# Reordering the attention loop into even steps, with self q and k refilled by quarters

## The diff under test

The order of the loop's body is new on every engine. It has eight steps, each with one cross pair; the self units stand one in a step, but for two transposed score units in step 4 and two products in step 6. The self scores 5, 6 and 7 of a batch move into the next iteration, and the shifts are transposed, copied and placed in two halves instead of one. Self q and k are refilled in four quarters instead of two halves. O2T and the shift rows get tiles of their own, and the copies of x and z that wait for the self output are written to held tiles and moved by two DMAs of SP's queue. The number of scores, exponentials and products is unchanged. In the diff, the body of PE is shown in its new order alone (the old one is in the listing above); the bodies of ACT and DVE follow the same order and are left out.

```diff
         tf = sa("affine_T", [P, KD, S])
-        O2T = tf
+        O2T = sa("O2T", [P, KD, S])
...
+        zh, xh = sa("z_held", [P, TT, D]), sa("x_held", [P, TT, D])
...
-        my = OY[:, 1, :]
+        my = sa("shift_rows", [P, S])
...
-        DENSE = [("P3bT", -3), ("v01", 0), ("T0", 1), ("v11", 0), ("logits", -3), ("T1", 1), ("q0", 1), ("P2T", -1),
-                 ("YT0", -2), ("P2q", -1), ("P2k", -1), ("q1", 1), ("YT1", -2), ("k0", 1), ("YT2", -2), ("ranks", -3),
-                 ("k1", 1), ("v00", 1), ("YT3", -2), ("P2v", -1), ("q2", 1), ("P3aT", -2), ("P3am", -2), ("k2", 1),
-                 ("v10", 1), ("q3", 1), ("k3", 1), ("XOm", 0)]
+        DENSE = [("P3bT", -3), ("v01", 0), ("v11", 0), ("logits", -3), ("T0", 1), ("T1", 1), ("q0", 1), ("P2T", -1),
+                 ("k0", 1), ("P2q", -1), ("YT0", -2), ("P2k", -1), ("q1", 1), ("YT1", -2), ("v00", 1), ("v10", 1),
+                 ("k1", 1), ("ranks", -3), ("q2", 1), ("k2", 1), ("YT2", -2), ("q3", 1), ("k3", 1), ("YT3", -2),
+                 ("P2v", -1), ("P3aT", -2), ("XOm", 0), ("P3am", -2)]
         HI_JOBS = ("T0", "T1", "P2q", "P2k")
         dbank = {job: n % 2 for n, (job, _) in enumerate(DENSE)}
-        HEAD = ("T0", "T1", "q0", "k0", "q1", "k1", "v00", "q2", "k2", "v10", "q3", "k3")
+        HEAD = ("T0", "T1", "q0", "k0", "q2", "q1", "v10", "k1", "k2", "q3", "v00", "k3")
         D_USE = [Uses(DENSE[k::2], [job for job in HEAD if dbank[job] == k]) for k in range(2)]
         D_HI = [Uses([u for u in DENSE[k::2] if u[0] in HI_JOBS]) for k in range(2)]
-        ST_USE = Uses([("X0", 0), ("Y0", -2), ("X1", 0), ("Y1", -2), ("Y2", -2), ("X2", 0), ("Y3", -2), ("Y4", -2),
-                       ("X3", 0), ("Y5", -2), ("Y6", -2), ("X4", 0), ("Y7", -2), ("X5", 0), ("X6", 0), ("X7", 0)])
-        SCORES = [("negy", -2), ("X2", 0), ("X3", 0), ("X4", 0), ("X5", 0), ("X6", 0), ("Y0", -1), ("X7", 0), ("Y1", -1),
-                  ("Y2", -1), ("Y3", -1), ("Y4", -1), ("X0", 1), ("Y5", -1), ("X1", 1), ("Y6", -1), ("Y7", -1)]
+        ST_USE = Uses([("X0", 0), ("Y0", -2), ("X1", 0), ("Y1", -2), ("X2", 0), ("Y2", -2), ("X3", 0), ("Y3", -2),
+                       ("X4", 0), ("Y4", -2), ("Y5", -2), ("X5", 0), ("Y6", -2), ("X6", 0), ("Y7", -2), ("X7", 0)])
+        SCORES = [("X2", 0), ("Y5", -2), ("X3", 0), ("Y6", -2), ("X4", 0), ("Y7", -2), ("negy1", -2), ("X5", 0),
+                  ("X6", 0), ("Y0", -1), ("X7", 0), ("Y1", -1), ("X0", 1), ("Y2", -1), ("X1", 1), ("Y3", -1),
+                  ("negy0", -1), ("Y4", -1)]
...
+        def y1_batch(i, t):
+            return i - 1 if t < 5 else i - 2
+
         def pe_Y1(pe, i, t):
-            b = i - 1
+            b = y1_batch(i, t)
             if not has(b):
                 return
-            if t % 4 == 0:
+            if t % 2 == 0:
                 for n in range(2):
-                    pe.wait_ge(qk_placed[n][t // 4], b * 32 + 32)
+                    pe.wait_ge(qk_placed[n][t // 2], b * 32 + 32)
             for s in range(2):
                 wait_before(pe, scores_free[s], S_USE[s].upto(f"Y{t}", i))
             for q in range(TT):
@@ -445,15 +450,15 @@
                     if q == TT - 1:
                         last.then_inc(scores_full[s], 1)
 
-        def pe_negy(pe, i):
-            if not has(i - 2):
+        def pe_negy(pe, i, half):
+            if not has(i - 1 - half):
                 return
 
             for s in range(2):
-                pe.wait_ge(scores_free[s], S_USE[s].upto("Y7", i - 1))
-            wait_before(pe, scores_free[0], S_USE[0].upto("negy", i))
+                pe.wait_ge(scores_free[s], S_USE[s].upto(("Y3", "Y7")[half], i))
+            wait_before(pe, scores_free[0], S_USE[0].upto(f"negy{half}", i))
             for q in range(TT):
-                last = pe.transpose(Sn[0][0:H, q * P:(q + 1) * P], nmy[:, q, :], ident[:, :])
+                last = pe.transpose(Sn[0][0:H // 2, q * P:(q + 1) * P], nmy[:, q, half * HT:(half + 1) * HT], ident[:, :])
             last.then_inc(negy_full, 1)
 
...
-            if u == 0:
-                pe.wait_ge(shift_placed, b * 32 + 32)
+            if u % 4 == 0:
+                pe.wait_ge(shift_placed, b * 64 + 32 + 8 * u)
...
             def body(i):
                 pe_XT(pe, i, 0)
                 pe_P3bT(pe, i)
                 pe_v(pe, i, 0, 1)
+                pe_Y2(pe, i, 0)
                 pe_X1(pe, i, 2)
                 if first(i):
                     pe_biases(pe)
                 pe_v(pe, i, 1, 1)
+                pe_logits(pe, i)
                 pe_XAV(pe, i, 0)
+                pe_YAV(pe, i, 0)
+                pe_Y1(pe, i, 5)
+
+                pe_XT(pe, i, 1)
+                pe_T(pe, i, 0)
                 pe_T(pe, i, 1)
+                pe_Y2(pe, i, 1)
                 pe_X1(pe, i, 3)
                 pe_qk(pe, i, "q", 0)
                 pe_XAV(pe, i, 1)
+                pe_YAV(pe, i, 1)
+                pe_Y1(pe, i, 6)
+                pe_P2T(pe, i)
+
+                pe_XT(pe, i, 2)
+                pe_qk(pe, i, "k", 0)
                 pe_Y2(pe, i, 2)
                 pe_X1(pe, i, 4)
                 pe_P2(pe, i, "P2q")
                 pe_XAV(pe, i, 2)
                 pe_YAV(pe, i, 2)
+                pe_Y1(pe, i, 7)
+                pe_YT(pe, i, 0)
+
+                pe_XT(pe, i, 3)
+                pe_negy(pe, i, 1)
                 pe_P2(pe, i, "P2k")
+                pe_Y2(pe, i, 3)
                 pe_X1(pe, i, 5)
                 pe_qk(pe, i, "q", 1)
                 pe_XAV(pe, i, 3)
+                pe_YAV(pe, i, 3)
+
+                pe_XT(pe, i, 4)
                 pe_YT(pe, i, 1)
+                pe_v(pe, i, 0, 0)
+                pe_Y2(pe, i, 4)
+                pe_X1(pe, i, 6)
+                pe_v(pe, i, 1, 0)
+                pe_XAV(pe, i, 4)
                 pe_YAV(pe, i, 4)
+                pe_Y2(pe, i, 5)
+                pe_Y1(pe, i, 0)
+                pe_qk(pe, i, "k", 1)
+
+                pe_XT(pe, i, 5)
+                pe_ranks(pe, i)
+                pe_qk(pe, i, "q", 2)
                 pe_Y2(pe, i, 6)
+                pe_X1(pe, i, 7)
+                pe_qk(pe, i, "k", 2)
+                pe_XAV(pe, i, 5)
                 pe_YAV(pe, i, 5)
+                pe_Y1(pe, i, 1)
+
+                pe_XT(pe, i, 6)
                 pe_YT(pe, i, 2)
+                pe_qk(pe, i, "q", 3)
                 pe_Y2(pe, i, 7)
                 pe_X1(pe, i, 0)
                 pe_qk(pe, i, "k", 3)
+                pe_XAV(pe, i, 6)
+                pe_YAV(pe, i, 6)
+                pe_YAV(pe, i, 7)
+                pe_Y1(pe, i, 2)
+
+                pe_XT(pe, i, 7)
+                pe_YT(pe, i, 3)
+                pe_X1(pe, i, 1)
+                pe_P2(pe, i, "P2v")
+                pe_P3aT(pe, i)
                 pe_XAV(pe, i, 7)
+                pe_Y1(pe, i, 3)
 
                 pe_XO(pe, i, 0, 0)
+                pe_P3am(pe, i)
                 pe_XO(pe, i, 0, 1)
+                pe_negy(pe, i, 0)
                 pe_XO(pe, i, 1, 0)
+                pe_Y1(pe, i, 4)
                 pe_XO(pe, i, 1, 1)
 
...
-            def neg_y(i):
-                if not has(i - 2):
-                    return
-                act.wait_ge(negy_full, i - 1)
-                if first(i - 2):
-                    for s in zeroed:
-                        act.wait_ge(s, 16)
-                act.activation(my[0:H, :].bitcast(F32R), Sn[0][0:H, 0:S], ACT.Copy).then_inc(scores_free[0], 1)
+            def neg_y(i, half):
+                b = i - 1 - half
+                if not has(b):
+                    return
+                act.wait_ge(negy_full, b * 2 + half + 1)
+                act.activation(my[0:H // 2, :].bitcast(F32R), Sn[0][0:H // 2, 0:S], ACT.Copy).then_inc(scores_free[0], 1)
 
...
-                    dve.tensor_reduce(nmy[:, :, HT * s + t], bank(Sn[s]), AX_X, ALU.max,
+                    dve.tensor_reduce(nmy[:, :, HT * (t // 4) + 4 * s + t % 4], bank(Sn[s]), AX_X, ALU.max,
...
-                    hold(pool, st_base, b * 16)
-                pool.tensor_copy(xk[:, :, :], xb[:, :, :]).then_inc(xk_ready, 1)
-                if not first(b):
-                    hold(pool, ln_done["n2"], b)
-                pool.tensor_tensor(zk[:, :, :], z[:, :, :], both(sbo_r), ALU.add).then_inc(zk_ready, 1)
+                    hold(pool, moved, b * 32)
+                pool.tensor_copy(xh[:, :, :], xb[:, :, :]).then_inc(xk_ready, 1)
...
                 rs("z", i - 1)
+                rs("n1", i - 1)
                 norm_p(i, 2)
-                rs("n1", i - 1)
                 norm_p(i, 3)
+                keep_copies(i - 1)
                 norm_p(i, 4)
                 rs("x", i + 2)
                 norm_p(i, 5)
                 norm_p(i, 6)
-                scatter(i - 3)
+                xb_bias(i)
                 norm_p(i, 7)
+                scatter(i - 3, 0)
+                norm_p(i, 0)
+                scatter(i - 3, 1)
+                norm_p(i, 1)
                 rs("n2", i - 2)
```

(252 more changed lines are left out.)

18 lines of the change are left out of this document (removed).

## The computation

```python
x = x + cross_attention(layernorm(x), ctx)          # q,k,v: 16 heads x 64; softmax; Wo, bo
h = layernorm(x, ln1_g, ln1_b)
x = x + self_attention(h)                            # 16 heads x 16; softmax; wo, bo
h = layernorm(x, ln2_g, ln2_b)
# moe over all 4096 tokens: logits = h @ wr, two best experts of 8,
# places by cumulative count in token order, C = ceil(0.25 * T) places each
buf = zeros(E, C, D).at[top1, s1].set(h).at[top2, s2].set(h)
y = (relu(buf @ w1 + b1) @ w2 + b2) * 0.8
x = x + g1 * y[top1, s1] + g2 * y[top2, s2]
```

## Where the time went without the edit

| quantity | value |
|---|---|
| median of 3 runs | 1799.41 us (1799.26 to 1803.81) |
| the profiled execution | 1798.79 us, its span 1797.0 us |
| PE busy | 1623.4 us (90%) |
| DVE, ACT, POOL busy | 1011.8, 903.5, 946.0 us |
| chain that ended last, by engine | PE 64%, DVE 12%, issue 8%, ACT 6%, POOL 5%, DMA 3% |
| 200 to 500, 500 to 800, 800 to 1100 us | PE busy 286.76, 285.55, 285.38 us of each 300, granted clock 1.00 |
| 1250 to 1400 us, where the loop drains | PE busy 84.15 us of 150, granted clock 0.60 |
| 1400 to 1797 us, the experts | PE busy 372.99 us of 397, granted clock 0.96 |
| self q and self k placed, issue to landing | median 3.6 and 4.2 us |

### Profiler output for the unedited kernel

How to read it: one execution, slowest core, us unless ns; L and a number is a source line. 1 busy time by engine, 2 the same in 40 slices (tenths; PEclk the granted TensorE clock), 3 DMA queues, 4 the chain that set the end, 5 groups by cost and what they waited for, 6 DMA issues and landing times.

```text
span 1797.0 us, 36076 instructions
## 1 busy us (share of the span) xinstructions
PE 1623.4 (90%) x11975; PEld 1267.2 (71%) x11975; DVE 1011.8 (56%) x2361; ACT 903.5 (50%) x2390; POOL 946.0 (53%) x1018
## 2 busy tenths in 40 slices
PE   6989999999999999999999999998853699999996
PEld 5766676676767667676766667675531699999996
DVE  4455466566656666565656656566433555555542
ACT  4544545546464554546455453645310566666652
POOL 3554445464555555454554546455112577777773
PEclk9999999999999999999999999999655799999998
DMA  5020213122020213112121311202111544444332
GB/s 160 19 71 25 71 31 90 36 72 74 26 76 30 70 38 86 58 42 76 30 70 30 94 40 57 72 19 72 53 48 40 158 98 96 100 96 91 54 45 25
DMA packets 125218, 114.03 MB, mean 63 GB/s; under 512 B 30275, under 2 KB 120259, under 8 KB 125123
## 3 DMA queue, kind: packets, MB, share of 16 engines
q1 hardware_dynamic: 108736, 95.93, 18.7%
q0 software_dynamic: 16384, 16.86, 5.8%
HBM read 69.89 MB, written 42.60 MB: 63 GB/s over the span
## 4 chain that ended last, share of the span: by engine, by line
PE 64%; DVE 12%; issue 8%; ACT 6%; POOL 5%; DMA 3%; SPq 1%; DVEq 0%; POOLq 0%; ACTq 0%
PE dense L549 7%; PE dense L359 5%; PE dense L351 5%; PE scores L427 5%; PE dense L352 4%; PE dense L353 4%; PE scoresT L468 4%; PE attn_out L505 4%; ACT P_rows L896 3%; PE scores L443 3%; POOL P_rows L1661 3%; DVE neg_max L1200 2%; PE attn_out L351 2%; PE attn_out L352 2%; PE attn_out L353 2%
## 5 line engine op out<-in xcount | busy, mean ns | idle before, releaser
L1661 POOL TENSOR_SCALAR P_rows<-P_rows,rcx 128x256 f32<-128x256 f32 x512 | 465.1, 924 | 347.4 <-DVE rcx L1216 347.3
L896 ACT ACTIVATE P_rows<-scores,neg_max 128x256 f32<-128x256 f32 x512 | 235.7, 478 | 156.5 <-DVE neg_max L1200 156.5
L1200 DVE TENSOR_REDUCE neg_max<-scores 128x2 f32<-128x512 f32 x256 | 164.7, 685 | 63.4 <-PE scores L427 62.6
L920 ACT ACTIVATE PT<-scoresT 128x512 f32<-128x512 f32 x256 | 139.7, 603 | 119.9 <-PE scoresT L485 117.8
L1208 DVE TENSOR_REDUCE self_neg_max<-scores 128x2 f32<-128x512 f32 x256 | 164.0, 682 | 53.0 <-PE scores L443 53.0
L1529 DVE TENSOR_TENSOR Hl<-hid,Hh 128x512 fp32r<-128x512 f32 x128 | 85.9, 692 | 137.2 <-ACT Hh L1076 137.2
L468 PE MATMUL scoresT<-ident,P_rows 128*128 128x128 f32 x1024 | 139.0, 279 | 23.2 <-ACT PT L920 22.2
L427 PE MATMUL scores<-KT,QT 64*128 64x256 f32 x1024 | 145.2, 401 | 11.6 <-ACT self_out_T L881 6.1
L468 PEld LDWEIGHTS scoresT<-ident,P_rows 128*128 128x128 f32 x1024 | 111.5, 141 | 51.2 <-issue 25.1
L505 PE MATMUL attn_out<-PT,Vx 128*64 128x256 f32 x1024 | 140.5, 396 | 0.9 <-DVE PT L1224 0.9
L1729 POOL DMA_INDIRECT out_rows<-ys,idx x64 | 114.5, 1789 | 48.6 <-DVE ys L1545 30.5
(11 more groups left out here) (246 smaller groups left out, 4378.8 us busy)
## 6 DMA issues: line engine op xcount, KB each, us to landing
self_q<-self_q_rows SPq DMA_DIRECT2D x64, 192.0 KB, 3.6
self_k<-self_k_rows SPq DMA_DIRECT2D x64, 192.0 KB, 4.2
self_q_rows<-q_parts_hi SPq DMA_DIRECT2D x64, 128.0 KB
self_k_rows<-k_parts_hi SPq DMA_DIRECT2D x64, 128.0 KB
w1s<-in_L_ffn_w SPq DMA_DIRECT2D x8, 1024.0 KB, 5.3
w2s<-in_L_ffn_w SPq DMA_DIRECT2D x8, 1024.0 KB, 7.5
xt<-in_x SPq DMA_DIRECT2D x16, 256.0 KB, 3.1
ct<-in_ctx SPq DMA_DIRECT2D x16, 256.0 KB, 2.7
```

The lines of the kernel that those rows point to most:

```text
L896: last = act.activation(PN[:, r, s, q, :], bank(Sn[s])[:, q, :], ACT.Exp, bias=nm[:, q, h:h + 1], accum_out=den[:, r, 2 * s + q:2 * s + q ...
L920: act.activation(PT[:, 2 + 2 * (u % 2) + s, :], Sp[s][:, :], ACT.Exp, scale=YS).then_inc(scoresT_free[s], 1)
L1200: dve.tensor_reduce(nm[:, :, 2 * t + s], bank(Sn[s]), AX_X, ALU.max, negate=True)\
L1661: last = pool.tensor_scalar(PN[:, t % 2, s, q, :], PN[:, t % 2, s, q, :], rcx[:, t % 2, 2 * s + q:2 * s + q + 1], None, ALU.mult)
```

## Measured

Faster: a run takes 1.5% less time than it did.

The changed kernel takes 1774.44 us (median of 4 runs, 1769.53 to 1775.49); the kernel before took 1799.34 us on the same occasions. The ratio is 0.985, with a 95% interval of 0.9829 to 0.987: faster by 1.5%. The profiled execution, 1769.53 us with a span of 1767.8 us, is the fastest of the four, so its differences run a little above the median's 25 us. The experts' part behind the loop is not touched: its first transposition starts at 1364.12 us instead of 1393.00, 28.9 us earlier, and the span ends 29.2 us earlier. Nearly all of the gain comes from ahead of it.

A forecast was written before the change was run, and what follows sets the result against it. The prediction took TensorE to bound the loop, with only its idle 3.77 us a period winnable; 2.9 us of waits removed less 0.4 and 1.0 given back made 1.5 us a period, 23 us over 15.5 periods: 1777 us, range 1761 to 1796.

The forecast's parts named there:

- the sum behind it: Loop over batches: 2.9 - 0.4 - 1.0 = 1.5 us a period, over 15.5 periods 23 us won.
- the step that only PE's idle 3.77 us of a period could be won: Loop over batches: TensorE busy 75.87 of 79.64 us, so only the idle 3.77 us can be won, 15 to 16 times.
- The step on removed waits: PE's loop waits for ACT (20.2 us), self output O (13.1) and copied shifts (5.6) should go: 2.9 us a period.
- The step on what is given back: Loop costs: second shift transposition 0.38 us; shifts queued behind q and k stores 1 to 1.5 us a period.
- The prediction's strongest way to a slower kernel: SP queue's stores drain slower, so shifts and first quarter each hold PE about 2.5 us a period; slower by over 0.3%: 0.12.
- Its worst case: Slower SP queue, both holds of about 2.5 us in every period against 2.5 us net won: 1838 us.
- The 1810 us that it gave for half of it: Slower SP queue: 1810 us if only half of the worst-case loss comes.
- the drained end: The end, where nothing covers the extra round trip: may lose 1 to 2 us.

## Afterwards

### Why the prediction was right, and what it had wrong

The forecast was 1777 us in 1761 to 1796, faster with 0.77; measured were 1774.44. The time was right by luck, since the sum behind it was not. It started from the step that only PE's idle 3.77 us of a period could be won, and that step failed: at full clock PE's busy time fell by 3.2 us (75.87 to 72.65) and its idle time stayed (3.77 and 3.68). The waits that the sum took out did go, but as much came back as other waits.

**The main cause.** In the steady loop PE does the same matmuls, and two small ones more, in 72.8 us of a period instead of 76.25, at full clock (the period less the idle time that the timeline marks), because they stand in another order. A part of this is shown to come from changes of shape, between groups that use the whole array and groups that use halves of its rows or parts of its columns: the new order has 48 in a period instead of 66. What shows it: one more small matmul put ahead of each cross score in the changed kernel cost 2.16 us more of PE's work in each period (36 us of the kernel's time, 1825.96 against 1789.49 us) when it used all 128 rows than when it used 64 like its neighbours. Of that, 0.12 us came at the one place of eight where the number of changes was the same, and some 0.3 us at most of the others. The Trainium skill has the rule, on its page "TensorEngine Tiling (Array Packing)", section Key Properties: a change of the tiling mode drains TensorE. The traces agree in kind: a transposed self score and the cross score behind it take 1.30 us as neighbours and 1.50 us apart, and a whole-array matmul between them costs 0.31 us more than one of 64 rows. The seven pairs of that kind and one pair of two self scores explain about 1.5 of the 3.45 us. In the kernel before, 14 changes less brought 1.1 us, 0.08 us each, and by that price too 18 changes make about 1.5 us. The other 2 us are not shown to come from changes of shape. Some of them may be waits too short for the profile to mark: a self score behind a projection of v starts 0.48 us after the start of the projection's last matmul in the old order (650.27 to 650.75) and 0.32 us in the new one (631.19 to 631.51). This stays open.

**The step on removed waits held, but for one size.** The prediction said that 2.9 us a period of waits would go (for ACT ahead of the cross transposition, for the self output, for the copied shifts). From 200 to 1250 us they went from 38.9 us to 0.7. With one transposed self score and its exponential put back at the end of a step, the wait for ACT returned, 0.74 us in each period where 1.4 was expected, and the kernel took 1787.7 us.

**The step on what is given back was too small.** It counted 1.0 us for the shifts behind the stores of k, out of a computed 1 to 1.5, and 0.4 for a second transposition of two matmuls, which took 0.2. The shifts came at 1.5 to 3.4 us (29.4 us in 14 times). Two waits were not in the sum: two of the transposed self scores now stand close behind a cross transposition and wait for DVE to empty the bank (0.3 and 1.3 us a period), and the new transposition of the maxima waits 0.4 us. Over the 11 steady periods PE's idle time is 3.96 us on average against 3.40: up by 0.6, where the sum had it down by 1.9 (2.9 - 1.0).

**What the wait cost beyond itself was missed.** In 7 of these 11 periods the granted clock fell to 0.50 for some microseconds behind the wait for the shifts, and PE's work took 74.4 us instead of 72.8: 1.6 us each time, 11 us in this execution. With the shifts issued ahead of the stores of k the clock stayed at 1.00 in all steady periods and the kernel took 1727.3 us. The prediction's strongest way to a slower kernel was this very queue; it was worth 47 us, but it stood against a gain larger than the one that was summed. Its worst case, two waits of 2.5 us in every period against 2.5 us won, gives 1838 us as it said. The 1810 us that it gave for half of it doesn't follow: half of that loss would be 1819 us, and waits of half the length no loss at all.

**The balance.** For the 11 periods from the fourth on, the average goes from 79.57 to 77.71 us: work -2.4 us (-3.4 of it at full clock, about +1.0 by the clock) and idle +0.6 us, together -1.9 us, where 1.5 had been forecast. They make 20.5 of the 29.2 us of the two profiled executions, and 9 us came ahead of them. The last period gained 0.8 us, and from its end to the experts' first transposition 1.5 us were lost, as forecast for the drained end (1 to 2).

**Was the reordering of the other engines needed?** Two kernels in which only PE's order was changed, in the kernel before, point to yes: with three cross scores moved next to self scores, and then four self products moved next to others besides, they had 60 and 52 changes of shape instead of 66, but took 1846 and 1848 us, since PE's idle time rose by 2.3 and 2.8 us a period and the clock fell in many of them. PE's whole new order on top of the old order of the other engines was not run. The even steps did not lower the sum of the waits. That they are what lets PE's groups stand in the new order without more waits is the reading that fits these runs; it is not shown by itself.

### What to carry to other kernels

When a reordering is priced, compare start to start of a group by its neighbours in the trace, not only the waits: on an engine that is busy 95% of a period, the order itself can be worth nearly as much as all the idle time (3.45 us of work against 3.77 us idle here). Put groups of the same array shape together, but check that what each of them needs is there by then. For each new semaphore wait behind a DMA, look at what stands ahead of it in its queue: moving two small transfers ahead of six large ones was worth 47 us here, almost twice the whole change.

### What the runs showed of the hardware

- A busy PE hides losses: the same instructions, with two small matmuls more in the second, took 75.87 us of busy time in one order and 72.65 in the other at a granted clock of 1.00, with almost the same idle time.
- A wait of PE of 1.96 us in one place of a period was followed by 0.50 of the clock and 1.6 us of lost work; in the two periods before it the same wait was 1.59 and 1.54 us and the clock stayed at 1.00. All 7 falls of the steady loop began within 2 us of the end of that wait, of 1.93 to 2.63 us; the four periods with 1.54 to 1.77 us had none. That border does not hold for the other kernels: with the extra matmul on 64 rows a wait of 2.61 us in the same place left the clock at 1.00, and with it on 128 rows the clock fell behind one of 1.44 us. In the kernel before with three cross scores moved, periods with 5.75 us idle in all had a clock of 1.00, and a later one with the same idle time 0.96. So neither the length of the wait nor the total of idle time tells whether the clock falls.
- A queue can hold up a small transfer: two shift transfers behind six stores of k landed some 3.5 us after their issue (738.28, PE goes on at 741.80), while PE needed them at 739.84.
